# A linear-attention and routed-FFN layer on one core: features beside the QKV products, attention by 128 tokens

## What was changed

`feature_phase` takes the place of `project_phase` and of the rope and feature part of `mix_phase`; `attention_phase` takes the rest. Route and FFN stages are as before. The feature stage makes two sweeps over the eight blocks, K and V first, Q second, in slots of one product (24 matmuls) each; a tile's norm, swap, rope, scale, feature product and sine follow in later slots, the feature product six slots (LAG) behind. The normalised x is stored after its use in the first sweep and loaded again in the second. Norms of four tiles are summed into eight rows, rooted and inverted there, stored, and read back spread over the partitions. Rope comes ahead of the scale by the norm. Features go to memory. Wo is loaded and split at the end of the second sweep. The attention stage loads features and V, lays out K's features on ACT, and steps by 128 tokens.

The core of the diff (declarations, the SyncE part and most waits cut; removed lines are in the functions above):

```diff
+def feature_phase(nc, x, w_qkv_t, b_qk, identity, head_sums, cos_t, sin_t, features, phase, v_bias, w_o_t, h_scratch,
+                  norm_scratch, feat_scratch, v_scratch, region_a, held):
...
+    SLOTS = 2 * TILES
+    SWEEP = blocks * SLOTS
+    ALL = 2 * SWEEP
+    K_TILES = KV_HEADS // 2
+    Q_TILES = HEADS // 2
+    A_TILES = blocks * K_TILES
+    QK = A_TILES + blocks * Q_TILES
+    BATCH = 4
+    LAG = 6
+    MM_BANKS, STAGES, SWAPS, TURNS, RAWS = 3, 7, 3, 4, 4
+    PIECES = 6 * KT
...
+            def swap_halves(n):
+                b = n % SWAPS
+                sp.wait_ge(staged, n + 1)
+                if n >= SWAPS:
+                    sp.wait_ge(rot_done, n - SWAPS + 1)
+                for at in range(0, P, ROTARY_SHIFT):
+                    other = at ^ ROTARY_SHIFT
+                    sp.dma_start(swap[b][at:at + ROTARY_SHIFT, :], stage[n % STAGES][other:other + ROTARY_SHIFT, :]).then_inc(swapped[b], 16)
...
+            def store_norms(q):
+                sp.wait_ge(bounded, q + 1)
+                sp.dma_start(norm_scratch[q], inverse[q % 2][0:2 * BATCH, :]).then_inc(norm_stored, 16)
+            def spread_norms(q):
+                sp.wait_ge(norm_stored, 16 * (q + 1))
+                for j in range(BATCH):
+                    if q:
+                        sp.wait_ge(scaled, BATCH * (q - 1) + j + 1)
+                    src = norm_scratch[q, 2 * j:2 * j + 2, :].unsqueeze(1).to_broadcast([2, HEAD, TOK_BLOCK])
+                    sp.dma_start(spread[j][:], src).then_inc(spread_in[j], 16)
+
...
+            def rotate(n):
+                st, sw, bb = stage[n % STAGES], swap[n % SWAPS], block_of(n)
+                dve.wait_ge(cs_in[bb % 2], 32 * (bb // 2 + 1))
+                dve.wait_ge(swapped[n % SWAPS], 64 * (n // SWAPS + 1))
+                nc.vector.tensor_tensor(st[:], st[:], cs[bb % 2][:, 0, :], ALU.mult).then_inc(cos_done, 1)
+                dve.wait_ge(sine_done, n + 1)
+                dve.wait_ge(cos_done, n + 1)
+                nc.vector.tensor_tensor(st[:], st[:], sw[:], ALU.add).then_inc(rot_done, 1)
+            def invert(q):
+                inv = inverse[q % 2][0:2 * BATCH, :]
+                dve.wait_ge(rooted, q + 1)
+                nc.vector.reciprocal(inv, inv).then_inc(inverted, 1)
+                dve.wait_ge(inverted, q + 1)
+                nc.vector.tensor_scalar(inv, inv, 1e6, None, ALU.min).then_inc(bounded, 1)
+            def scale(n):
+                dve.wait_ge(spread_in[n % BATCH], 16 * (n // BATCH + 1))
+                dve.wait_ge(rot_done, n + 1)
+                nc.vector.tensor_tensor(stage[n % STAGES][:], stage[n % STAGES][:], spread[n % BATCH][:], ALU.mult).then_inc(scaled, 1)
+
...
+            for g in range(ALL + LAG + 2):
+                if v_of(g - 1) is not None:
+                    add_v_bias(g - 1, v_of(g - 1))
+                if front_at(g) is not None:
+                    measure(front_at(g))
+                if tile_of(g - 2) is not None:
+                    rotate(tile_of(g - 2))
+                if front_at(g) is not None:
+                    normalise(front_at(g))
+                if 0 <= g - LAG - 1 < ALL:
+                    fraction(g - LAG - 1)
+                if batch_at(g - 1) is not None:
+                    invert(batch_at(g - 1))
+                for i in pieces_at(g):
+                    low_piece(i)
+                if front_at(g - 1) is not None:
+                    low(front_at(g - 1))
+                if 0 <= g - LAG < ALL and (g - LAG >= SWEEP or g % 2 == 0):
+                    scale(tile_of_unit(g - LAG))
+
...
+            def root(q):
+                act.wait_ge(norm_done, BATCH * (q + 1))
+                if q >= 2:
+                    act.wait_ge(norm_stored, 16 * (q - 1))
+                nc.scalar.activation(inverse[q % 2][0:2 * BATCH, :], norm_ps[0:2 * BATCH, :], ACT.Sqrt).then_inc(rooted, 1)
+
...
+            def norm(n):
+                j, q = n % BATCH, n // BATCH
+                pe.wait_ge(squared, n + 1)
+                if j == 0 and q:
+                    pe.wait_ge(rooted, q)
+                at = 2 * (BATCH - 1 - j)
+                nc.tensor.matmul(norm_ps[:], sums[:, at:at + P], squares[n % 2][:], start=(j == 0),
+                                 stop=(j == BATCH - 1)).then_inc(norm_done, 1)
+            def unit(e):
+                n = tile_of_unit(e)
+                pe.wait_ge(scaled, n + 1)
+                if e >= 2:
+                    pe.wait_ge(turn_done, e - 1)
+                kind = 1 + e % 2 if e < SWEEP else 0
+                nc.tensor.matmul(pair_ps[e % 2][:], feat_w[:, kind, :], stage[n % STAGES][:], start=True, stop=True).then_inc(p_done, 1)
+
...
+            for g in range(ALL + LAG):
+                if g < ALL:
+                    product(g)
+                if tile_of(g - 1) is not None:
+                    norm(tile_of(g - 1))
+                if front_at(g) is not None:
+                    transposes(front_at(g))
+                if 0 <= g - LAG < ALL:
+                    unit(g - LAG)
+
...
+def attention_phase(nc, x, feat_scratch, v_scratch, own_token, o_bias, router, router_bias, out, score_out, scale_out,
+                    wo_hi, wo_lo):
...
+            for t in range(tiles + 2):
+                if t < tiles:
+                    for s in (SPT * t, SPT * t + 1):
+                        mask(s)
+                if 0 < t <= tiles:
+                    add_bias(t - 1, 0)
+                if t < tiles:
+                    for s in (SPT * t, SPT * t + 1):
+                        low(s)
+                if t >= 2:
+                    route(t - 2)
+                if 0 < t <= tiles:
+                    add_bias(t - 1, 1)
...
+                for g in range(4):
+                    tok = slice(first + g * GROUP, first + (g + 1) * GROUP)
+                    for r in range(2):
+                        half = slice(r * HEAD, (r + 1) * HEAD)
+                        last = nc.tensor.matmul(att_ps[s % 2][r][:, g * P:(g + 1) * P], kf[s // SPT % 2][half, s % SPT * 4 + g, :, :],
+                                                qf[bk % 2][half, :, tok], start=True, stop=True)
...
+            for t in range(tiles + 1):
+                if t < tiles:
+                    for s in (SPT * t, SPT * t + 1):
+                        scores_of(s)
+                if t:
+                    output(t - 1, 0)
+                if t < tiles:
+                    for s in (SPT * t, SPT * t + 1):
+                        context_of(s)
+                if t:
+                    output(t - 1, 1)
```

More of the change, by code:

```diff
@@ new lines, in feature_phase @@
+    SLOTS = 2 * TILES
[9 more added lines that the diff above has]
+    PIECES = 6 * KT
+    assert K_TILES == TILES == BATCH and Q_TILES == SLOTS
+    with ExitStack() as ctx:
+        sb = lambda n, s, d=F32: ctx.enter_context(nc.sbuf_tensor("p_" + n, s, d))
+        ps = lambda n, s: ctx.enter_context(nc.psum_tensor("p_" + n, s, F32))
+        sem = lambda n: ctx.enter_context(nc.semaphore("p_" + n))
+        wa, wb = region_a, [sb(f"wb_{e}", [P, KT, TOK_BLOCK], F32R) for e in ("hi", "lo")]
+        h_hi = [held[0], sb("h_hi1", [P, KT, TOK_BLOCK], F32R)]
+        h_lo = [held[1], sb("h_lo1", [P, KT, TOK_BLOCK], F32R)]
+        raw = [sb(f"raw{b}", [P, TOK_BLOCK]) for b in range(RAWS)]
+        xt = [sb(f"xt{b}", [P, width]) for b in range(2)]
+        stage = [sb(f"stage{b}", [P, TOK_BLOCK]) for b in range(STAGES)]
+        squares = [sb(f"squares{b}", [P, TOK_BLOCK]) for b in range(2)]
+        swap = [sb(f"swap{b}", [P, TOK_BLOCK]) for b in range(SWAPS)]
+        turns = [sb(f"turns{b}", [P, TOK_BLOCK]) for b in range(TURNS)]
+        whole = sb("whole", [P, TOK_BLOCK])
+        inverse = [sb(f"inverse{b}", [P, TOK_BLOCK]) for b in range(2)]
+        spread = [sb(f"spread{b}", [P, TOK_BLOCK]) for b in range(BATCH)]
+        vout = [sb(f"vout{b}", [P, TOK_BLOCK]) for b in range(2)]
+        cs = [sb(f"cs{b}", [P, 2, TOK_BLOCK]) for b in range(2)]
+        vb = sb("vb", [P, TOK_BLOCK])
+        ident = sb("ident", [P, P])
+        sums = sb("sums", [P, P + 2 * BATCH - 2])
@@ L436, in mix_phase @@
-        v_in = sem("v_in")
-        v_ready = sem("v_ready")
+        bias = sb("bias", [P, Q_TILES + K_TILES])
+        stats = sb("stats", [P, 2, 6])
+        moments = [sb(f"moments{b}", [P, 2]) for b in range(2)]
+        var_eps = sb("var_eps", [P, 1])
+        rstd = [sb(f"rstd{b}", [P, 1]) for b in range(2)]
+        neg_half = sb("neg_half", [P, 1])
+        mm = [ps(f"mm{b}", [P, TOK_BLOCK]) for b in range(MM_BANKS)]
+        turn = [ps(f"turn{b}", [P, KT // 2, P]) for b in range(2)]
+        norm_ps = ps("norm_ps", [P, TOK_BLOCK])
@@ new lines, in feature_phase @@
+        pair_ps = [ps(f"pair_ps{b}", [P, TOK_BLOCK]) for b in range(2)]
+        consts_in = sem("consts_in")
+        x_in = [sem(f"x_in{b}") for b in range(2)]
+        half_set = sem("half_set")
+        measured = sem("measured")
+        rstd_step = sem("rstd_step")
```

(305 more changed lines are left out.)

1051 lines of the change are left out of this document (301 added, 750 removed).

## The computation

```python
h = layernorm(x)
q, k, v = h @ Wq.T + bq, h @ Wk.T + bk, h @ Wv.T + bv      # heads of 64
q, k = q * cos + rotate_half(q) * sin, k * cos + rotate_half(k) * sin
def features(x):                                           # R: 32 x 64
    x = x / maximum(sqrt(sum(x * x, -1)), 1e-6)
    p = einsum('...d,ed->...e', x, R)
    return concatenate([sin(p), cos(p)], -1) / 8
kv  = einsum('bhsf,bhsd->bsfd', features(k), v)            # over heads, token by token
out = einsum('bhsf,bsfd->bhsd', features(q), kv).reshape(b, s, 1024)   # heads are not moved back
x = x + layernorm(out @ Wo.T + bo)
x = x + layernorm(ffn(layernorm(x)))                       # top half of the tokens by h @ w_r
```

## Where the time went without the edit

| what | value |
|---|---|
| time, median of 3 | 3350.11 us (3346.86 to 3350.5) |
| profiled execution | span 3351.8 us; no time of its own is recorded beside it |
| PE busy | 3028.9 us (90%), 13758 instructions |
| PEld busy | 2376.9 us (71%) |
| DVE busy | 1875.1 us (56%) |
| ACT busy | 887.3 us (26%) |
| POOL busy | 457.0 us (14%) |
| transfers | 262.64 MB, mean 78 GB/s |

### Its profile

One profiled execution on the slowest core, in us unless ns is written; L12 is line 12 of the kernel. 1 busy time (PEld: TensorE's weight loads), 2 busy tenths in 40 slices (PEclk: granted clock), 3 DMA queues, 4 the chain that ended last, 5 costly groups with the idle time before them and its releaser, 6 DMA issues. The chain is left out here.

```text
span 3351.8 us, 40444 instructions
## 1 busy us (share of the span) xinstructions
PE 3028.9 (90%) x13758; PEld 2376.9 (71%) x13758; DVE 1875.1 (56%) x2310; ACT 887.3 (26%) x1268; POOL 457.0 (14%) x453
## 2 busy tenths in 40 slices
PE   4999999999589888988892799999998799999995
PEld 3777777777366656666572688888886688888884
DVE  5666656655677878787854444444444344444444
ACT  4222232222342333323310322221223222221211
POOL 0000000000223433334322200000002400000003
PEclk9999999999778999989995899999999899999998
DMA  4111111111544444435321411111112511111111
GB/s 146 63 57 67 66 57 66 60 63 41 138 133 107 118 110 116 119 91 135 100 57 50 164 50 50 50 44 50 44 50 88 182 44 50 50 50 48 46 44 69
DMA packets 160938, 262.64 MB, mean 78 GB/s; under 512 B 50388, under 2 KB 83798, under 8 KB 160856
## 3 DMA queue, kind: packets, MB, share of 16 engines
q1 hardware_dynamic: 151320, 227.95, 22.9%
q0 software_dynamic: 9536, 33.58, 2.8%
HBM read 202.69 MB, written 58.77 MB: 78 GB/s over the span
## 5 line engine op out<-in xcount | busy, mean ns | idle before, releaser
L1487 DVE TENSOR_TENSOR f_acc<-f_o_ps,f_acc 128x512 f32<-128x512 f32 x512 | 346.5, 689 | 245.8 <-PE f_o_ps L1709 245.8
L231 DVE RECIPROCAL squares<-squares 128x512 f32<-128x512 f32 x96 | 321.9, 3353 | 277.4 <-ACT squares L282 277.4
L1709 PE MATMUL f_o_ps<-f_w_hi,f_h_hi 128*128 128x512 f32 x1024 | 402.4, 393 | 18.5 <-DVE f_acc L1487 17.3
L1691 PE MATMUL f_h_ps<-f_xt_hi,f_w_hi 128*128 128x512 f32 x1024 | 402.1, 393 | 13.6 <-DVE f_xt_lo L1494 13.6
L1709 PE MATMUL f_o_ps<-f_w_lo,f_h_hi 128*128 128x512 f32 x1024 | 401.8, 392 | 0.0
L1709 PE MATMUL f_o_ps<-f_w_hi,f_h_lo 128*128 128x512 f32 x1024 | 401.2, 392 | 0.0
L1691 PE MATMUL f_h_ps<-f_xt_lo,f_w_hi 128*128 128x512 f32 x1024 | 400.6, 391 | 0.0
L1691 PE MATMUL f_h_ps<-f_xt_hi,f_w_lo 128*128 128x512 f32 x1024 | 400.2, 391 | 0.0
L1581 ACT ACTIVATE f_w_hi<-f_raw 128x1024 fp32r<-128x1024 f32 x128 | 134.9, 1054 | 920.0 <-DMA f_raw<-in_w 920.0
L1475 DVE TENSOR_TENSOR f_w_lo<-f_raw,f_w_hi 128x1024 fp32r<-128x1024 f32 x128 | 156.3, 1221 | 336.0 <-ACT f_w_hi L1581 336.0
L325 PE MATMUL mm<-h_hi,w_hi 128*128 128x512 f32 x768 | 316.2, 412 | 2.5 <-DVE h_lo L210 2.5
(11 more groups left out here) (186 smaller groups left out, 4754.6 us busy)
## 6 DMA issues: line engine op xcount, KB each, us to landing
f_raw<-in_w SPq DMA_DIRECT2D x128, 512.0 KB, 3.6
qk_scratch<-stage SPq DMA_DIRECT2D x96, 256.0 KB, 2.0
qk_in<-qk_scratch SPq DMA_DIRECT2D x96, 256.0 KB, 2.8
qk_swap<-qk_scratch SPq DMA_DIRECT2D x384, 64.0 KB, 2.5
xt<-in_x SPq DMA_DIRECT2D x32, 512.0 KB, 3.8
xr<-in_x SPq DMA_DIRECT2D x32, 512.0 KB, 4.8
out_x<-xr SPq DMA_DIRECT2D x32, 512.0 KB, 3.8
v_scratch<-stage SPq DMA_DIRECT2D x32, 256.0 KB, 2.1
```

The costliest lines, as they stand in the source:

```text
L231: nc.vector.reciprocal(sq[:], sq[:]).then_inc(recip_done, 1)
L1487: nc.vector.tensor_tensor(acc[at], o_ps[j % O_BANKS][:], acc[at], ALU.add).then_inc(added, 1)
L1691: last = nc.tensor.matmul(h_ps[b][f][:], a, w, start=(k == 0 and t == 0), stop=(k == KT - 1 and t == 2))
L1709: last = nc.tensor.matmul(o_ps[j % O_BANKS][:], a, b, start=(f == 0 and t == 0), stop=(f == FT - 1 and t == 2))
```

## Measured

New time over old: 1.0541, so slower.

The kernel after the change takes 3529.29 us (median of 4, 3525.18 to 3534.92) against 3349.31 us: ratio 1.0541, 95% interval 1.0526 to 1.0555. It is 180 us slower where 200 us less were forecast. The profiled execution took 3534.92 us; its span is 3533.1 us.

The account below looks back on a forecast made before the run. TensorE's work was taken to set the time up to the route stage: 1020 us feature stage plus 540 us attention make 1560 us against 1760 us, so 200 us off 3350 us; predicted 3150 us, range 3080 to 3250 us.

Parts of the forecast that it names:

- Little TensorE work is removed: Up to the route stage: 128 feature products move beside the QKV products, taking waits and low clock out of the mix.
- a forecast of 540 us: Attention stage: 32 steps of 128 tokens take 525 us, opening and drain 15 us.
- 16.4 us: Attention stage, a step of 128 tokens: 48 x 0.23 + 2 x 2.7 us, with scores at most 1.7 us per 64 tokens.
- some 20 us of slack: Attention stage: scores alternating row halves may save some 20 us, left out of the sum.
- opening and drain: Attention stage: 15 us on top of the 525 us of steps.
- The first stage's work of 870 us: Feature stage: the products, norms and transposes that fill 870 us before the change stay.
- 115 us of feature products: Feature stage: 128 feature products, each delaying the row by about 0.9 us, add about 115 us.
- 35 us for the opening, the lag and stalls: Feature stage: 35 us allowed for the opening, the lag of six slots and stalls at transposes.
- VectorE stays below TensorE in both sweeps: Feature stage: wide reciprocals (322 us of VectorE) become 24 short-partition ones, so VectorE stays below TensorE.
- The strongest way to the other side: Feature stage: norm chain outlasts the lag, 24 batches each stall TensorE 9 to 10 us; chance of slower 0.10.
- The reciprocal kept its length: Feature stage, norm chain: a reciprocal still takes near 3.35 us for its row length.

## Review

### Why the prediction was wrong

The main cause: the transfer that spreads the inverse norms over the partitions reads two rows, each repeated 64 times, and by its DMA share such a transfer ran on two of the sixteen DMA engines. While spreads ran alone the share was 0.13 to 0.14 and the rate 51 to 54 GB/s; four of 256 KB take about 20 us a batch of four tiles. SyncE's one queue was held up behind them (in one batch 10.5 us for the four issues, 5.0 us for the next store), and the transfers behind them, the swapped halves for the rope and the V stores, came late. With the same norms stored eightfold and read as sixteen rows, nothing else changed, the kernel took 3209.15 us in place of 3529.29 us, 0.9587 of the kernel before. So the change without this transfer's form is 4% faster, and the form costs 320 us. The feature stage falls by 328 us between the two, from 1422 to 1094 us: TensorE is idle 261 us less, and busy 67 us less with the same instructions, at a granted clock of 0.97 in place of 0.87.

The Trainium skill has the rule on the page "DMA: Bandwidth & Descriptors", in "Rules for kernel authors": an outermost dimension of size c below 16 "confines the whole DMA to at most c engines". These traces agree: with 2, 4 and 16 outer rows the DMA share was about 0.13, 0.2 and 0.9, and the rate about 50, 98 and 229 to 389 GB/s.

Point by point:

- Little TensorE work is removed, and the waits and the low clock of the mix go away: right for the attention stage, which took 515 us for a forecast of 540 us, at a clock of 0.96 where the mix had 0.88. A step took 15.2 us, not 16.4 us, because the scores of 64 tokens took 1.03 us in place of 1.71 us. The prediction had left some 20 us of slack for the scores' new order; 32 steps at 1.2 us less make 39 us, and opening and drain took some 28 us (by difference) for a forecast of 15 us. The new order alternates the two halves of the array's rows: the first three score matmuls of a run span 0.60 us before, the first six 0.60 us after. K's layout changed as well, and no run isolates either. The Trainium skill's page "TensorE: Matmul & The Clock Gate", in "Part 3: Packing small matmuls — row/col tiling", says that a weight load overlaps running matmuls only where their row groups differ. The faster alternating order fits that, but the "only" does not hold here as it stands: the output products use all rows and start 0.23 us apart, although each has a weight load of 0.19 us. In the feature stage, though, waits and a low clock (0.87) came back.
- The first stage's work of 870 us, plus 115 us of feature products, plus 35 us for the opening, the lag and stalls, makes 1020 us: this is the step that failed. The stage took 1422 us. The sum has no term for the new transfers; the 35 us had to hold all waiting, and it was the mis-sized term: the spreads alone added 396 us to the stage. With the spreads left out after the first batch it took 1026 us and the kernel 3137.78 us, next to the 3150 us forecast, so the first two terms held in the main. The 396 us are some 17 us for each of the 23 batches left out.
- VectorE stays below TensorE in both sweeps: true as work (594 us busy in 1422 us), and no protection. It worked in program order and stood 286 us for swaps, 123 us for spreads and 92 us for V stores; TensorE stood 326 us for its scaled tiles.
- The strongest way to the other side: the norm chain outlasts the lag of six slots, which costs 230 us and gives 3380 us: near in place, since VectorE did stand in program order with a lowered clock behind it, but wrong in mechanism and size. With the spreads still issued but nobody reading or waiting for them, the kernel still took 3525.73 us. Not the chain's latency but the transfers behind the spreads set the time. The reciprocal kept its length on 8 partitions, 3.34 us, as forecast.

What went wrong in the method: the prediction gave the spreads no price of their own. The page of before could not give one: its transfers land in a median of 2.0 to 4.8 us, and those that it lists move 32 rows or more each. The spread was a new form for which no row stood, and its outer count of two was there to be read in the diff.

What stays open: with sixteen rows the stage is still 68 us longer than without spreads (1094 and 1026 us), and VectorE still waits 121 us for swaps and 89 us for spreads. Whether that is the bytes moved (96 spreads of 256 KB), the second trip's latency or the one queue was not tried. The late issue of the transfers behind the spreads (SyncE held up) and their late landing once issued are parted only roughly. With each norm row stored twice and read as four rows, SyncE issued the four spreads of a batch in 2.53 us, as fast as with sixteen rows (2.50 us; all 96 issues together 61 us against 57 us, and 228 us with two rows), and the kernel still took 3309.53 us, 100 us more; V stores landed in a median of 7.6 us there, 8.1 us with two rows and 3.6 us with sixteen. So most of these 100 us go with late landing rather than late issue, though no run isolates it; how the 320 us divide was not measured.

### What to carry to other kernels

Read the outer count of every new transfer, above all of a broadcast: 2 and 4 rows moved about 50 and 98 GB/s here, and the repair (store eight copies, read them as sixteen rows) left every compute instruction as it was. A slow transfer in a shared queue cost through its neighbours here: look at DMA share and GB/s in the stretch where an engine waits for a transfer, and at what was issued ahead of it, rather than at the transfer that is waited for. Here a DMA share of 0.13 beside waits for transfers meant that few engines were at work, not that the bandwidth was used up.

### What the runs showed of the hardware

- The DMA share went with the outer rows of a transfer: 0.13 with 2, about 0.2 with 4, up to 0.9 with 16.
- Issuing can be held up too: in one batch four two-row spreads took SyncE 10.52 us and the next store 4.97 us. Four-row spreads took 2.53 us and 1.46 us, sixteen-row spreads 2.50 us and 0.59 us.
- Repeated reading of a row cost nothing that can be seen behind two outer rows: 128 different rows gave 3529.23 us, two rows read 64 times each 3529.29 us.
- VectorE's rounding of 128x512 took a mean of 816 ns before and 424 ns after. The mean before mixes two kinds: 72 of the 128 records overlap no POOL instruction and take 422 ns on average, at most 430 ns; the other 56 take 1323 ns on average, as the one of 1.52 us at 1417.65 us, while POOL worked from 1417.14 us for 1.74 us. After the change only 2 overlap POOL. So the long ones go with POOL's work; no run isolates the cause.
